# Order of the dimensions in the scratch transfers of a DLRM tower: a leading count of 32 instead of 4

**Profiler page.** How to read it: one execution, slowest core, us unless ns; L and a number is a source line. 1 busy time by engine, 2 the same in 40 slices (tenths; PEclk the granted TensorE clock), 3 DMA queues, 4 the chain that set the end, 5 groups by cost and what they waited for, 6 DMA issues and landing times.

```text
span 2258.4 us, 32423 instructions
## 1 busy us (share of the span) xinstructions
PE 1891.0 (84%) x7080; PEld 1362.5 (60%) x7080; DVE 1592.1 (70%) x4741; ACT 1389.7 (62%) x4502; POOL 1316.8 (58%) x1036
## 2 busy tenths in 40 slices
PE   0278888889889888989888998898898889888998
PEld 0156666666656566666656665666666666666673
DVE  1146777778768678767777786787687777777784
ACT  1176666657656666766666676666667666666770
POOL 7365666667556566656656675665566555444540
PEclk9888999999999999999999998999999999999999
DMA  2244554455445455545545554454455445444440
GB/s 88 88 114 110 116 121 110 114 119 119 113 110 125 108 118 120 116 114 117 122 109 116 120 124 110 111 124 112 113 119 115 113 115 121 111 108 118 97 88 1
DMA packets 118515, 248.70 MB, mean 110 GB/s; under 512 B 10945, under 2 KB 39873, under 8 KB 118242
## 3 DMA queue, kind: packets, MB, share of 16 engines
q0 software_dynamic: 45056, 138.44, 32.3%
q1 hardware_dynamic: 73314, 108.97, 15.0%
HBM read 100.57 MB, written 12.59 MB: 50 GB/s over the span
## 4 chain that ended last, share of the span: by engine, by line
DMA 41%; PE 25%; SPq 14%; DVE 10%; issue 6%; ACT 2%; POOL 1%; DVEq 1%; ACTq 0%
DMA base<-turned 30%; DMA turned<-columns 11%; PE bank L583 9%; SPq L205 7%; DVE chain L475 7%; PE bank L585 7%; PE bank L584 7%; SPq L203 4%; SPq L196 3%; ACT work L342 2%; POOL rows L229 1%; DVE columns L452 1%; SPq L208 1%; PE bank L654 1%; DVE pair_z L425 1%
## 5 line engine op out<-in xcount | busy, mean ns | idle before, releaser
L342 ACT ACTIVATE work<-bank,x_rows 128x128 f32<-128x128 f32 x4096 | 1164.4, 376 | 314.6 <-PE bank L585 302.8
L475 DVE SCALAR_TENSOR_TENSOR chain<-bank,x_rows,chain 128x128 f32<-128x128 f32 x3072 | 853.8, 340 | 424.8 <-PE bank L585 419.2
L583 PE MATMUL bank<-w_h,cur_h 128*128 128x512 f32 x2048 | 907.2, 443 | 267.8 <-ACT work L342 238.3
L584 PE MATMUL bank<-w_h,cur_l 128*128 128x512 f32 x2048 | 842.6, 411 | 0.0
L585 PE MATMUL bank<-w_l,cur_h 128*128 128x512 f32 x2048 | 839.4, 410 | 0.0
L583 PEld LDWEIGHTS bank<-w_h,cur_h 128*128 128x128 f32 x2048 | 410.6, 200 | 550.4 <-ACT work L342 267.7
L255 POOL TENSOR_TENSOR scaled_sum<-work 128x512 f32<-128x512 f32 x256 | 344.2, 1344 | 523.7 <-ACT work L342 494.2
L585 PEld LDWEIGHTS bank<-w_l,cur_h 128*128 128x128 f32 x2048 | 409.8, 200 | 96.2
L584 PEld LDWEIGHTS bank<-w_h,cur_l 128*128 128x128 f32 x2048 | 413.3, 202 | 69.6
L241 POOL TENSOR_TENSOR pair_lo<-pair_z,pair_hi 128x1024 fp32r<-128x1024 f32 x128 | 306.9, 2398 | 130.2 <-ACT pair_hi L321 116.0
L475 DVE SCALAR_TENSOR_TENSOR chain<-bank,x_rows,scaled_sum 128x128 f32<-128x128 f32 x1024 | 286.4, 340 | 114.6 <-PE bank L585 107.3
(11 more groups left out here) (53 smaller groups left out, 663.9 us busy)
## 6 DMA issues: line engine op xcount, KB each, us to landing
work<-work POOLq DMA_DIRECT2D x256, 512.0 KB, 8.6
rot<-turned SPq DMA_DIRECT2D x256, 256.0 KB
base<-turned SPq DMA_DIRECT2D x64, 256.0 KB
turned<-columns SPq DMA_DIRECT2D x192, 64.0 KB
last_hl<-turned SPq DMA_DIRECT2D x64, 128.0 KB
rows<-tbl,ids_now POOLq DMA_INDIRECT x256, 7.0
work<-w SPq DMA_DIRECT2D x1, 2048.0 KB, 10.0
wt_sb<-wt SPq DMA_DIRECT2D x2, 512.0 KB, 8.9
```

Of the source, the lines that this page charges most:

```text
L342: mul = act.activation(scaled[:, d, g, N * j:N * j + N], bank[:, U_SCALED + g % 2, N * j:N * j + N], ACT.Copy, scale=x_rows[:, r % 8, f, d ...
L475: dve.scalar_tensor_tensor(chain[:, d, j, :], bank[:, U_CHAINED + g % 2, N * j:N * j + N], x_rows[:, slot % 8, GROUP * (GROUPS + g) + j, d ...
L583: pe.matmul(acc, wh, hi, start=start, stop=False)
L584: pe.matmul(acc, wl, hi, start=False, stop=False)
```

**Starting point.**

| | before |
|---|---|
| time, median of 3 runs | 2259.63 us (2258.7 to 2260.18) |
| profiled execution: its own time, its span | 2260.23 us, 2258.4 us |
| TensorE (PE) busy | 1891.0 us (84%) |
| VectorE (DVE) busy | 1592.1 us (70%) |
| ScalarE (ACT) busy | 1389.7 us (62%) |
| GpSimd (POOL) busy | 1316.8 us (58%) |
| mean granted TensorE clock | 0.927 |
| software DMA queue, share of 16 engines | 32.3% |

**Computes.**

```python
e = jnp.stack([tbl_f[ids[:, f]] for f in range(32)], axis=1)      # [1024, 32 fields, 32]
x0 = prev = e
for W in (filter_0, filter_1):                                    # 32*32 -> 128, 32*128 -> 128
    z = jnp.einsum('bhd,bmd->bhmd', x0, prev).reshape(b, h * m, d)
    prev = jax.nn.relu(jnp.einsum('bpd,pn->bnd', z, W[0]))
    outs.append(prev)
z = jnp.sum(jnp.concatenate(outs, axis=1), axis=-1)               # [1024, 256]
h = jnp.maximum(jnp.concatenate([z, dense_ctx], axis=1) @ W_top1 + b_top1, 0.0)
h = jnp.maximum(h @ W_top2 + b_top2, 0.0)
y = h @ W_top3
```

**Modification.** The program's scratch transfers get another order of dimensions: the field (32) comes first and the copy (4 or 2) second. Partition p of `rot` and `base` then holds field p // 4 and copy p % 4, and the first filter's rows are laid out to match. The three writes become eight, two for each quadrant of 32 partitions of `columns`. The read of `last_hl` becomes two. The semaphore counts follow. Both low parts (`pair_lo` and `cur_l`) are made by GpSimd before and after.

```diff
-            def rows_from(slot, first, copies, step, count):
+            def rows_from(slot, first, step, copies, count):
 
-                return bass.AP(turned.tensor, (slot * TURNED + first) * COLS,
-                               [[step, copies], [COLS, F], [1, count]])
+                return bass.AP(turned.tensor, slot * TURNED * COLS + first,
+                               [[COLS, F], [step, copies], [1, count]])
 
             def write_columns(k):
 
                 sp.wait_ge(columns_made, k + 1)
-                for n in range(3):
-                    sp.dma_start(rows_from(k % 4, F * n, 4, P, P), columns[:, n // 2, :]).then_inc(turned_out, 16)
+                for n in range(4):
+                    quadrant = slice(F * n, F * n + F)
+                    sp.dma_start(rows_from(k % 4, P * n, 2 * F * COLS, 2, P), columns[quadrant, :, :]
+                                 ).then_inc(turned_out, 16)
+                    sp.dma_start(rows_from(k % 4, F * COLS + P * n, 0, 1, P), columns[quadrant, 0, :]
+                                 ).then_inc(turned_out, 16)
 
             def read_columns(k):
 
-                sp.wait_ge(turned_out, 48 * (k + 1))
+                sp.wait_ge(turned_out, 128 * (k + 1))
                 wait_count(sp, paired, 4 * (k - 1))
                 for a in range(4):
-                    sp.dma_start(rot[:, k % 2, a, :], rows_from(k % 4, 4 * a, 4, COLS, COLS)).then_inc(rot_in[k % 2], 16)
+                    sp.dma_start(rot[:, k % 2, a, :], rows_from(k % 4, 4 * a * COLS, COLS, 4, COLS)).then_inc(rot_in[k % 2], 16)
                 wait_count(sp, pair_used, 3 * (k - 1))
-                sp.dma_start(last_hl[:, k % 2, :].bitcast(F32), rows_from(k % 4, 2 * F, 2, 0, COLS)
-                             ).then_inc(last_in[k % 2], 16)
+                for n in range(2):
+                    sp.dma_start(last_hl[F * n:F * n + F, k % 2, :].bitcast(F32),
+                                 rows_from(k % 4, 2 * F * COLS, 0, 1, COLS)).then_inc(last_in[k % 2], 16)
                 wait_count(sp, base_ready, k)
-                sp.dma_start(base[:], rows_from(k % 4, 0, 4, 0, COLS)).then_inc(base_in, 16)
+                sp.dma_start(base[:], rows_from(k % 4, 0, 0, 4, COLS)).then_inc(base_in, 16)
...
-    kk, m = r // 32, r % 32
+    kk, m = r % 4, r // 4
...
-    w1b[:F, 0] = 0
+    w1b[0::4, 0] = 0
```

More of the change, by code:

```diff
@@ L450, in turn_rows @@
                         dve.wait_ge(fifth_lo, tiles_before(i, r, inner, 4) + 1)
-                    wait_count(dve, turned_out, 48 * (i + 4))
+                    wait_count(dve, turned_out, 128 * (i + 4))
                     dve.transpose(columns[:].rearrange("p h (d b) -> p h d b", d=DQ),
@@ L600, in pair_products @@
                 else:
-                    pe.wait_ge(last_in[slot % 2], 16 * (k // 2 + 1) if isinstance(k, int) else 8 * (k + 1 - slot % 2) + 8)
+                    pe.wait_ge(last_in[slot % 2], 32 * (k // 2 + 1) if isinstance(k, int) else 16 * (k + 1 - slot % 2) + 16)
                     mm = pe.matmul(acc, w1_e[0:64, :], last_hl[:, slot % 2, :], start=False, stop=True)
```

**After the run.** Run time went down by 16.8%.

| | before | after |
|---|---|---|
| time, median | 2259.16 us (2252.0 to 2260.18) | 1878.26 us (1876.43 to 1879.47) |
| span of the profiled execution | 2258.4 us | 1876.5 us |
| PE busy | 1891.0 us | 1763.3 us |
| PE not busy (span less busy) | 367.4 us | 113.2 us |
| mean granted clock | 0.927 | 0.992 |

The ratio is 0.8319, 95% interval 0.83 to 0.8337: 381 us less. The span falls by 381.9 us, of which 254.2 us is idle time of TensorE and 127.7 us is busy time of TensorE, for the same 7080 matmuls.

A forecast was written before the change was run, and what follows sets the result against it. The prediction took a two-step loop of waits through the scratch transfers to bound the kernel, at 33 us a step, and TensorE next. 2260 - 215 (idle) - 40 (clock) = 2005, plus 10 for VectorE bursts: 2015 us, range 1940 to 2110.

The forecast's parts named there:

- the small leading count made the reads long: Scratch transfers: reads with outermost count 4 use only 4 engines; with 32, the transfers' part falls from 38.5 to roughly 20 us.
- the ratio of four: Read of base: landing takes four times as long, 22.73 us against about 5.3 us, which fits only 4 engines of 16.
- who shares the blame: Scratch transfers every second step: writes 7.79 us, last_hl read holding SyncE's queue 5.88, base 22.73; with read issues 38.5 us.
- TensorE binds next: After the change the loop of transfers no longer binds and TensorE does.
- The loop's own time: Chain of waits over two steps: (28 + 20) / 2 = 24 us a step, so it no longer binds.
- The landing of base: Read of base on the hardware queue: 5.3 us, stretched by the other queue to 8 to 10 us.
- the clock's return: TensorE's matmuls after idle stretches, granted clock 0.50: fewer stretches return some 0.6 us a step, 40 us.
- the idle time returned: TensorE idle 238.3 us because ScalarE waits for base: about 215 us of it removed.
- The 10 us added for VectorE's bursts: Waits of TensorE for VectorE, busy 1592 us in bursts: bursts now met more often, 10 us added.
- The rival: GpSimd's accumulating transfers: delayed by eight small writes and bursts on all 16 engines, about 2290 us; chance of slower 0.05.

**Why the direction was right and the size was not.**

The forecast was 2015 us (1940 to 2110); measured were 1878.26 us. The mechanism was right in the main, and the terms of the sum were too small, the clock's by far.

**Right: the small leading count made the reads long, and that set the pace.** This is the main cause of the outcome. With the reads changed alone (rot, base and last_hl) the kernel took 1879.14 us against 2255.66, as much as with the whole change. With everything as after but a leading count of 4 again in the reads of rot and base (the same bytes, from other rows), it took 2085.38 us; with 8 it took 1887.04, with 2 it took 2809.13. ScalarE's wait for base went from 438.7 to 21.5 us, and the time to land from 22.73 to about 4.7 us. That few DMA engines are behind it, as the forecast had it, fits these times, but no record names the engines.

**Luck: the ratio of four.** The forecast took it as a sign of 4 engines that base needed 22.73 us to land, four times the 5.3 us of queue work in a block. That ratio does not measure the count: with a count of 2 for rot and base, base landed 16.07 us after its issue, sooner and not later, because SyncE's queue had stood still for 23.7 us in the issues before it.

**Right, but incomplete: who shares the blame.** The forecast counted the 5.88 us for which SyncE's queue stood in the issue of last_hl, but spoke only of counts of 4. The read of last_hl had a leading count of 2; changing that read alone brought 132 us (one execution), as the issue of base behind it fell from 6.06 to 0.73 us. The eight writes alone brought 48 us, and nothing once the reads were mended. With both in place, the count of rot and base was worth another 207 us (2085.38 to 1878.26).

**Right: TensorE binds next.** The chain of waits is 85% TensorE after, and it is busy for 94% of the span. The loop's own time had been put at 24 us a step, less than the 26.6 us measured. The landing of base had been put at 8 to 10 us, twice the 4.7 us it took; as the loop no longer binds, this cost nothing.

**Wrong: the clock's return, put at 40 us, was 127.7 us.** This is the step that failed: "fewer idle stretches should return some 0.6 us a step, 40 us". It was 2.0 us a step (127.7 / 64). TensorE's busy time fell from 1891.0 to 1763.3 us for the same matmuls, at a granted clock of 0.927 before and 0.992 after. The forecast had read one window of 2 us at a clock of 0.50 and charged it once a step. More windows around it, in the kernel before (window; us, busy us of PE, PEld, DVE, ACT, POOL, PEclk, DMA share, GB/s), were:

```profile
1000.00:1002.00 2.00, 0.00 (x0) 0.00 (x0) 0.53 (x3) 0.10 (x1) 0.00 (x0) 1.00 0.22 73
1002.00:1004.00 2.00, 0.39 (x1) 0.39 (x2) 0.00 (x0) 2.00 (x8) 0.27 (x1) 0.69 0.11 32
...
1006.00:1008.00 2.00, 2.00 (x6) 1.57 (x5) 1.13 (x4) 1.07 (x4) 1.07 (x1) 0.50 0.85 187
1008.00:1010.00 2.00, 2.00 (x7) 1.58 (x6) 0.78 (x3) 1.49 (x5) 0.34 (x1) 0.61 0.62 135
1010.00:1012.00 2.00, 2.00 (x11) 1.61 (x10) 2.00 (x6) 1.65 (x6) 1.46 (x2) 1.00 0.28 80
...
1038.00:1040.00 2.00, 2.00 (x6) 1.52 (x6) 0.00 (x0) 1.29 (x6) 1.69 (x3) 0.50 0.13 22
...
1054.00:1056.00 2.00, 2.00 (x6) 1.50 (x6) 2.00 (x8) 1.59 (x5) 0.68 (x1) 0.50 1.04 249
```

The first matmul after the pause (start us, us, what, idle before it and its releaser):

```profile
1003.61 0.80 PE L583 MATMUL bank<-w_h,cur_h 128*128 128x512 f32 x1 [4.24 <-ACT work L342]
```

TensorE stood idle for 4.24 us before 1003.61; in this pause the granted clock fell, and TensorE then ran at half clock (1.2 GHz) until about 1009.3, some 5.7 us and not 2. In the same 66 us, two steps, the clock was 0.50 again from 1038 and from 1054, after pauses of 3.52 and 2.11 us. The page had the right size all along: a mean clock of 0.927 over 2258 us is 165 us of lost clock, against 15 us after (0.008 x 1876.5), a difference of 150 us, of which part fell into idle time. The Trainium skill, TensorE: Matmul & The Clock Gate, section "Part 1: The HAM clock gate", has the array at half rate when idle and at full rate when busy. The trace agrees, with 0.50 after each of these pauses and 0.99 in the middle of the kernel that hardly pauses; both changes come late, as the clock was still 1.00 from 1000 to 1002, with TensorE idle, and 0.50 for 5.7 us of work.

The price does not go with the length of the pauses alone. Against the kernel after, with the waits of TensorE for ScalarE of each kernel:

| kernel | waits | idle in one, us | busy time more, us | for one wait, us |
|---|---|---|---|---|
| as after, count 4 in rot and base | 47 | 2.7 | 71.4 | 1.5 |
| as before, last_hl's count 32 | 48 | 3.2 | 84.7 | 1.8 |
| as before, the eight writes | 59 | 3.4 | 108.6 | 1.8 |
| before | 62 | 3.8 | 127.7 | 2.1 |
| as after, count 2 in rot and base | 66 | 11.0 | 165.2 | 2.5 |

The price of one rises with its length at first, but from 3.8 to 11.0 us of idle time only from 2.1 to 2.5 us. That the clock is what raises busy time was read from the records' clock beside these sums; no run changed the clock by itself.

**Too small: the idle time returned.** 215 us were forecast and 254.2 measured. TensorE's wait for ScalarE went from 238.3 to 4.2 us, and its waits for the low parts at the start from 94.7 to 74.8 us; the first block's base was there 9.4 us sooner (copied at 63.1 and not at 72.5 us), which is about half of that. The 10 us added for VectorE's bursts did not come: TensorE waited 28.6 us for VectorE's chain, as before (28.4). The three misses sum to the error: (127.7 - 40) + (254.2 - 215) + 10 = 137 us, and 2015 - 1878 is 137.

**The rival did not happen.** GpSimd's accumulating transfers were feared to slow down under bursts on all engines. They landed in 4.8 us after, 8.6 us before. With the reads alone changed they took 4.8 us, with everything as after but a count of 8 or 4 in rot and base 5.3 or 8.4 us: it was the reads with a small count that delayed them.

**What to carry to other kernels.**

Look at the first number of each transfer's access pattern: one that is small, as a broadcast of 4 copies put first, makes the transfer last long (22.73 us here, 4.7 with 32 first), while the profile's mean share (15% here) still looks idle. A long issue in SyncE's queue points at the reads ahead of it. Putting the dimension of 32 first cost a reordering of weight rows and gave 17%. When a change will remove pauses of TensorE, price the clock from the page's mean granted clock over the span, and not from one window.

**What the runs showed of the hardware.**

- With a leading count of 2 in the reads of rot and base, the first block's reads took 29.0 us; with 4, 16.7; with 8, 10.9; with 32, 8.2. In the steady part of this kernel a count of 8 already lost almost nothing (1887 against 1878 us), since TensorE sets the pace there.
- SyncE's own queue stood still behind such reads: issuing last_hl took 5.88 us before (one read) and 1.05 us after (two), but 6.32 us for the same two where the rot reads ahead of them kept a count of 4. With a count of 2, four rot issues took over 15 us.
- The reads with a small count slowed the other queue too: the indirect gathers landed in 7.0 us before and in 3.9 us after, with more bytes a microsecond moving (110 and 133 GB/s). With the reads alone changed it was 3.9 us, with the writes alone 6.9, and with a count of 8 or 4 in rot and base 4.0 or 6.8.
